# Output biases added to x by GpSimd, and mask logits in two products of rank 64, in a two-layer adaLN kernel

## The chip, the cores and the metric

The program runs on 8 cores of one Trainium2 chip (two dies of four cores). Each core takes 2 of the 16 sequences, so there is nothing to exchange between cores. The metric is the device time in microseconds of the slowest core. Before the change it was 128.64 us, the median of 3 runs (128.59 to 128.97).

## The reference

x is 16 sequences of 256 tokens by 128 features, all in float32. Two adaLN layers follow one another, each with an attention-like and a feed-forward sublayer: four sublayers of the form

```
h = layernorm(x) * (1 + c) + s
x = x + gate * sublayer(h)
```

Scale c, shift s and gate come from a small product of the sequence's condition vector; the gate keeps its sign and has a size of at least 0.25. The kernel calls the sublayers SCAN, CHOOSE, ATTEND and GELU.

```
SCAN    g = sigmoid(h @ Wg + bg);  H_t = (1 - g_t) * H_{t-1} + g_t * h_t;  y = H @ Wout.T + bout
CHOOSE  lr = h @ m1                       (128 -> 64)
        mask_logits = lr @ m2 + mb        (64 -> 8 groups of 64)
        pick = argmax of each group of 64
        y = relu(h @ w1[pick]) @ w2[pick] + b2
ATTEND  16 heads of 64 with rotary embedding, causal softmax, output product; no bias
GELU    y = gelu(h @ U1 @ V1 + b1) @ U2 @ V2 + b2
```

Four biases matter here: bout, mb, and the two named b2 (CHOOSE's and GELU's).

## The kernel before

Each core holds its 2 sequences ("rows" r = 0, 1) as two tiles each of 128 tokens by 128 features in SBUF. All of x stays there from the load to the store. The program is written engine by engine: every engine (`sync`, `vector`, `gpsimd`, `scalar`, `tensor`) has one list of instructions in a fixed order, and waits on semaphores by count. No scheduler moves anything. So what an engine waits for holds everything behind it.

For each sublayer n and row r the steps are: statistics on VectorE (`find_stats`, `find_moments`, L306 to L317), the reciprocal root on GpSimd (`find_rstd`, L584), normalising on VectorE (`normalise`, L324), transposing on TensorE (`to_d_major`, L845), scale and shift on VectorE or ScalarE (`modulate`, L332 or L715), the sublayer, and at its end the gate (`apply_gate`, L341) and the addition to x (`add_step`, L299), both on VectorE. The gate itself is made by GpSimd (`gate_sign_of`, L589 and L592) and VectorE (`find_gate`, L363).

The opening, SCAN, is a chain: the products for the sigmoid (`find_z`, L864), two sigmoids on ScalarE (L697, L700), `gated_input` (L393) and `scan` (L398) on VectorE, and the output product on TensorE (`scan_out`, L874). Filler products (`keep_warm`, L840) keep TensorE at work while it waits.

Every bias is put into PSUM by a product of its own, ahead of the products that add to it: a stationary tile `ones`, whose first row is 1 and whose others are 0, times a tile that has the bias in its first row. These are `scan_bias` (L868, 256 columns, one for each row), `mask_bias` (L879, 512 columns, one for each of four tiles), `feed_bias` (L910, 256 columns, one for each row) and `down_bias` (L999, the same; its bias is multiplied by the gate first, at L671 on GpSimd). The first:

```
def scan_bias(r):
    pe.matmul(bank[SCAN_Y[r]][:, 0:T], ones[:, :], bout[:, :].unsqueeze(1).to_broadcast([P, NT, D]),
              start=True, stop=False)
```

A float32 product is two instructions in the trace, so a group of "x2" is one product.

CHOOSE multiplies m1 and m2 once (L937, from `m1T` and `m2`), ScalarE copies the result `m12` out of PSUM (L721), and each tile's logits are one product of hT with m12 (`find_logits`, L883). VectorE finds the largest of each group (`find_top`, L372) and compares (`find_hits`, L377). TensorE transposes the hits (`turn_hits`, L896), makes the hidden products (`find_hidden`, L888) and resolves ties (`find_first`, L903); ScalarE copies (L705, L711); VectorE makes `hid` (`pick_hidden`, L385); TensorE makes the output (`feed_out`, L917).

ATTEND is a loop over 16 units of two heads: `project` (L1028), `scores` (L1044), `turn` (L1056, L1061), `weigh` (L1076) and `project_out` (L1102) on TensorE, with rotary embedding and maxima on VectorE and GpSimd (L457 to L478, L620, L629) and exponentials on ScalarE. It begins before CHOOSE of row 1 has ended. GELU is `up` (L994) and `down` (L1007), with the last transposes (L845) of row 1 between the two halves of `down(0)`; at its end `add_gated` (L567) adds PSUM to x.

SyncE issues the loads in order. It waits for `cleared`, the memsets of VectorE (L403 to L408), before the load of the bias row (L277), and the loads behind it wait with it. ScalarE's queue loads the condition, `wg`, `bg` and `bout`, GpSimd's queue `ident` and `woutT`.

## Time and profile before

| | |
|---|---|
| median of 3 runs | 128.64 us (128.59 to 128.97) |
| the profiled execution's own time | 129.64 us |
| its span, slowest core (core 0) | 127.8 us |
| spans of the other cores | 125.0 to 126.7 us |
| granted TensorE clock, mean of each core | 0.999 to 1.000 |
| TensorE busy | 118.2 us, 93% |
| VectorE, ScalarE, GpSimd busy | 87.1, 70.1, 60.3 us |
| loads | 4.86 MB, done by about 22 us |

The profile is of one execution. Its page shows the slowest core; the same trace can be asked for every other core. A row of a timeline gives the start in us from the span's start, the duration in us, the engine, the line of the kernel, the operation and the tensors, and in brackets how long the engine was idle before and what ended that. A piece of the chain of waits gives the start, the length and whose work it is. The names of tensors are shortened: `m` stands for m2 or m12, `b` for several small ones.

### The profile page before, as it was taken

Reading aid. Unit: us, or ns where it says so; the run is one execution under the profiler, and the core shown is the slowest. Engines: PE = TensorE matmul, PEld = TensorE weight load, DVE = VectorE, ACT = ScalarE, POOL = GpSimd, SP = SyncE. Lnnn points to the kernel's source line nnn. Section 1 sums busy time; section 2 is a strip of 40 time slices with the busy share of each in tenths; the row PEclk is TensorE's granted clock in tenths of the full one; section 3 lists DMA queues with packets and bytes.
Section 4 is the critical chain, followed back from the end, with each engine's and each line's share of the span. In section 5 each row is a group of like instructions: output and inputs, shape, how many; then the busy total and the mean of one; then the engine's idle time right before and its main releaser. Section 6 shows DMA issues by size and latency. Waiting matters only on the chain.

```text
span 127.8 us, 2512 instructions; the slowest of 8 cores (125.0 to 127.8 us)
## 1 busy us (share of the span) xinstructions
PE 118.2 (93%) x772; PEld 86.2 (67%) x772; DVE 87.1 (68%) x348; ACT 70.1 (55%) x218; POOL 60.3 (47%) x64
## 2 busy tenths in 40 slices
PE   5989979999999988799999999999999997969991
PEld 1545746876585855576886787688678765748991
DVE  6545668655779779986787669869766983914411
ACT  3122570373126626757855865685586576954450
POOL 4243170202434919968597867487588750000200
PEclk9999999999999999999999999999999999999999
DMA  3588997000000000000000000000000000000011
GB/s 77 109 209 249 283 294 297 12 0 0 0 0 0 0 0 5 3 0 3 0 3 5 0 0 0 5 0 3 3 0 5 0 0 0 0 0 5 0 44 41
DMA packets 3459, 5.28 MB, mean 41 GB/s; under 512 B 979, under 2 KB 2389, under 8 KB 3446
## 3 DMA queue, kind: packets, MB, share of 16 engines
q1 hardware_dynamic: 2948, 4.99, 13.3%
q0 software_dynamic: 64, 0.13, 0.6%
q8 instruction: 6, 0.10, 0.4%
q10 hardware_dynamic: 434, 0.00, 0.2%
q14 instruction: 7, 0.06, 0.1%
HBM read 4.86 MB, written 0.26 MB: 40 GB/s over the span
## 4 chain that ended last, share of the span: by engine, by line
PE 78%; DVE 7%; DMA 5%; ACT 4%; issue 3%; SPq 1%; POOL 1%; DVEq 0%; ACTq 0%
PE bank L1028 10%; PE bank L1076 10%; PE bank L1044 9%; PE bank L1014 7%; PE bank L1056 7%; PE bank L1102 6%; DMA x<-in_x_dram 5%; PE bank L883 3%; PE bank L888 3%; PE bank L1007 3%; PE bank L917 3%; PE bank L994 3%; PE bank L1061 3%; ACT turned L752 2%; PE bank L879 2%
## 5 line engine op out<-in xcount | busy, mean ns | idle before, releaser
L620 POOL TENSOR_TENSOR rope_b<-rope_s,rope_tab 128x512 f32<-128x512 f32 x16 | 20.4, 1273 | 18.4 <-DVE rope_s L457 16.6
L584 POOL TENSOR_TENSOR rstd<-var_eps,minus_half 128x2 f32<-128x2 f32 x8 | 5.9, 740 | 32.6 <-DVE var_eps L317 32.5
L629 POOL TENSOR_TENSOR qk<-rope_a,rope_b 128x512 f32<-128x512 f32 x15 | 19.1, 1276 | 1.2
L752 ACT ACTIVATE turned<-bank 128x512 f32<-128x512 f32 x32 | 17.4, 596 | 2.7 <-PE bank L1061 2.5
L1028 PE MATMUL bank<-hT,w_attn 128*128 128x256 f32 x64 | 16.7, 383 | 1.1 <-DVE rope_a L460 1.1
L1076 PE MATMUL bank<-turned,val 128*64 128x256 f32 (+1 forms) x128 | 13.9, 338 | 1.6 <-ACT turned L752 1.6
L761 ACT ACTIVATE probs<-bank,nmax 128x256 f32<-128x256 f32 x32 | 15.4, 481 | 0.0
L1044 PE MATMUL bank<-qk 64*128 64x128 f32 (+1 forms) x128 | 14.8, 350 | 0.1
L478 DVE CUSTOM_DVE_ANT_0 bank<-bank,causal 128x256 f32<-128x256 f32 x32 | 14.8, 464 | 0.0
L1076 PEld LDWEIGHTS bank<-turned,val 128*64 128x64 f32 x128 | 8.0, 136 | 8.9 <-issue 6.7
L759 ACT ACTIVATE probs<-bank,nmax 128x128 f32<-128x128 f32 x32 | 11.8, 370 | 3.8 <-DVE nmax L478 3.8
L1056 PE MATMUL bank<-ident,probs 128*128 128x128 f32 x96 | 13.2, 273 | 0.0
L1028 PEld LDWEIGHTS bank<-hT,w_attn 128*128 128x128 f32 x64 | 11.0, 190 | 2.5 <-DVE rope_s L457 1.3
L773 ACT ACTIVATE val<-bank 128x256 f32<-128x256 f32 x12 | 4.6, 383 | 14.5 <-PE bank L1014 14.5
L1044 PEld LDWEIGHTS bank<-qk 64*128 64x128 f32 x128 | 8.4, 186 | 5.5 <-issue 4.1
L457 DVE STREAM_SHUFFLE rope_s<-bank 128x512 f32<-128x512 f32 x16 | 11.7, 729 | 0.0
L476 DVE CUSTOM_DVE_ANT_0 bank<-bank,causal 128x128 f32<-128x128 f32 x32 | 9.4, 294 | 2.9 <-PE bank L1044 2.9
L1056 PEld LDWEIGHTS bank<-ident,probs 128*128 128x128 f32 x96 | 11.0, 141 | 0.4 <-issue 0.3
L460 DVE TENSOR_TENSOR rope_a<-bank,rope_tab 128x512 f32<-128x512 f32 x16 | 10.8, 675 | 0.0
L1014 PE MATMUL bank<-w_attn,hT 128*128 128x256 f32 (+1 forms) x28 | 10.5, 458 | 0.0
L505 DVE TENSOR_TENSOR oT<-bank,turned 128x256 f32<-128x256 f32 x16 | 6.7, 419 | 3.7 <-PE bank L1076 3.7
L457 DVE LOAD_MASK_SELECT rope_s<-bank x16 | 0.2, 14 | 11.8 <-PE bank L1028 11.7
(117 smaller groups left out, 228.5 us busy)
## 6 DMA issues: line engine op xcount, KB each, us to landing
w_attn<-in_w_attn_dram SPq DMA_DIRECT2D x3, 512.0 KB, 8.2
wmod<-in_wmod_dram SPq DMA_DIRECT2D x4, 192.0 KB, 7.1
w<-in_w_dram SPq DMA_DIRECT2D x2, 256.0 KB, 6.7
rope_tab<-in_rope_dram SPq DMA_DIRECT2D x1, 512.0 KB, 9.0
woT<-in_woT_dram SPq DMA_DIRECT2D x1, 512.0 KB, 11.3
x<-in_x_dram SPq DMA_DIRECT2D x2, 128.0 KB, 4.4
out_dram<-x SPq DMA_DIRECT2D x2, 128.0 KB, 1.7
m<-in_m_dram SPq DMA_DIRECT2D x1, 128.0 KB, 7.6
```

The source lines that it names most:

```text
L457: dve.stream_shuffle(rope_s[:, u % 2, :], project_bank(u)[:, :], SWAP).then_inc(swapped, 1)
L478: dve.tensor_tensor_reduce(s[:, P:3 * P], s[:, P:3 * P], causal[:, :], -1.0, FAR, ALU.add, ALU.min, nmax[:, h % 4, 1:2]).then_inc(nmax_don ...
L620: pool.tensor_tensor(rope_b[:, u % 2, :], rope_s[:, u % 2, :], rope_tab[:, 2:4, :].rearrange("p a t -> p (a t)"), ALU.mult)\
L629: pool.tensor_tensor(qk[:, u % QK_DEPTH, :], rope_a[:, u % 2, :], rope_b[:, u % 2, :], ALU.add)\
L752: act.activation(turned[:, h % 4, :], turn_bank(u, side)[:, :], ACT.Copy).then_inc(turned_out, 1)
L759: act.activation(probs[:, h % 4, 0:P], s[:, 0:P], ACT.Exp, bias=nmax[:, h % 4, 0:1], scale=-1.0, accum_out=rsum[:, h % 4, 0:1])
L761: act.activation(probs[:, h % 4, P:3 * P], s[:, P:3 * P], ACT.Exp, bias=nmax[:, h % 4, 1:2], scale=-1.0, accum_out=rsum[:, h % 4, 1:2]).th ...
L1014: return pe.matmul(psum, hT[:, r, tok], w_attn[:, 2, cols], start=True, stop=True)
L1028: last = pe.matmul(project_bank(u)[:, i * T:(i + 1) * T], w_attn[:, i, cols], hT[:, r, :], start=True, stop=True)
L1044: last = pe.matmul(score_bank(h)[:, at], pair[:, queries], pair[:, keys], start=True, stop=True)
L1056: pe.transpose(turn_bank(u, side)[:, cols], probs[:, h % 4, cols], ident[:, :])
L1076: last = pe.matmul(weigh_bank(u)[side, kt * P:T], val[:, t, kt, head * DH:(head + 1) * DH], turned[:, h % 4, 2 * kt * P:(2 + kt) * P], sta ...
```

## The change

- `scan_bias`, `mask_bias`, `feed_bias`, `down_bias`, the product of m1 and m2, its copy, and the tiles `ones`, `bout`, `b2_gated`, `m12` are gone. The products that added to a bias now start their groups themselves.
- The three output biases come as one tile, [1, 3, 128] in memory, which ScalarE's queue writes to all 128 partitions. GpSimd multiplies it by the gate (`gate_bias`) and adds the product to x in place (`add_bias`, one for each row), once xn has been made from x. `add_step`, and `add_gated` of GELU, wait for that as well.
- The mask logits are two products: `reduce_h` makes the 64 values of lr for both tiles of a row, ScalarE copies them into `hm` (`hm_out`), and `find_logits` multiplies `hm` by `m2_bias`, whose row 64 is mb; row 64 of hm is 1 and the rows behind are 0.
- `find_gate(SCAN)` stands ahead of `gated_input(0)`, one filler product is added, and the loads of m1 and m2_bias take the place of those of m1T, m2 and the bias row.

```diff
...
             sp.dma_start(row_tiles(1), a["x"][:, NT:2 * NT, :]).then_inc(s_x[1], 16)
-            for dst, name in ((m1T, "m1T"), (m2, "m2")):
-                sp.dma_start(dst[0:DH, :], a[name]).then_inc(s_m12, 16)
+            sp.dma_start(full(m1), a["m1"]).then_inc(s_mask_w, 16)
             sp.wait_ge(cleared, 1)
-            sp.dma_start(bias[0:1, :], a["bias"]).then_inc(s_bias, 16)
+            sp.dma_start(m2_bias[0:RANK_MASK + 1, :], a["m2_bias"]).then_inc(s_mask_w, 16)
             load_modulation(CHOOSE)
...
             sp.dma_start(full(w2), a["w2"]).then_inc(s_w2, 16)
-            for dst, name in ((u1T, "u1T"), (v1, "v1"), (u2T, "u2T"), (v2, "v2"), (b1, "b1"), (b2, "b2")):
+            for dst, name in ((u1T, "u1T"), (v1, "v1"), (u2T, "u2T"), (v2, "v2"), (b1, "b1")):
                 sp.dma_start(full(dst), a[name]).then_inc(s_rank_w, 16)
...
             engine.wait_ge(each["gated"][r], nth("gated", n))
+            if n in BIASED:
+                engine.wait_ge(each["biased"][r], nth("biased", n))
             engine.tensor_tensor(row_tiles(r), row_tiles(r), step[:, r, :, :], ALU.add).then_inc(each["x"][r], 1)
...
             dve.memset(minus_half[:, :], -0.5)
-            dve.memset(ones[:, :], 0.0)
-            dve.memset(bout[:, :], 0.0)
-            dve.memset(bias[:, :], 0.0)
-            dve.memset(m1T[DH:, :], 0.0)
-            dve.memset(m2[DH:, :], 0.0)
-            dve.memset(b2_gated[:, :, :], 0.0).then_inc(cleared, 1)
-            dve.wait_ge(cleared, 1)
-            dve.memset(ones[0:1, :], 1.0).then_inc(consts_set, 1)
+            dve.memset(m2_bias[RANK_MASK:, :], 0.0).then_inc(cleared, 1)
+            dve.memset(hm[RANK_MASK:, :, :], 0.0).then_inc(cleared, 1)
+            dve.wait_ge(cleared, 2)
+            dve.memset(hm[RANK_MASK:RANK_MASK + 1, :, :], 1.0).then_inc(consts_set, 1)
             dve.wait_ge(s_x[0], 16)
...
             find_moments(SCAN, 1)
+            find_gate(SCAN)
             gated_input(0)
             scan(0)
-            find_gate(SCAN)
             normalise(SCAN, 1)
...
                     dve.wait_ge(each["y"][r], nth("y", n))
+                    dve.wait_ge(each["biased"][r], nth("biased", n))
                 dve.tensor_tensor(row_tiles(r), row_tiles(r), psum.rearrange("p (j d) -> p j d", j=NT), ALU.add)\
...
+
+            def gate_bias(n):
+                pool.wait_ge(gate_done, n + 1)
+                pool.tensor_tensor(bias_gated[:, BIASED.index(n), :, :], gate[:, n, :, :],
+                                   bias[:, BIASED.index(n), :].unsqueeze(1).to_broadcast([P, ROWS, D]), ALU.mult)\
+                    .then_inc(bias_gate_in, 1)
+
+            def add_bias(n, r):
+                pool.wait_ge(bias_gate_in, BIASED.index(n) + 1)
+                pool.wait_ge(each["xn"][r], nth("xn", n))
+                pool.tensor_tensor(row_tiles(r), row_tiles(r),
+                                   bias_gated[:, BIASED.index(n), r, :].unsqueeze(1).to_broadcast([P, NT, D]), ALU.add)\
+                    .then_inc(each["biased"][r], 1)
...
             find_rstd(SCAN, 1)
+            pool.wait_ge(s_bias, 16)
+            gate_bias(SCAN)
+            add_bias(SCAN, 0)
+            add_bias(SCAN, 1)
             pool.wait_ge(s_ident, 16)
...
             find_rstd(CHOOSE, 1)
+            gate_bias(CHOOSE)
+            add_bias(CHOOSE, 0)
+            add_bias(CHOOSE, 1)
             find_rstd(ATTEND, 0)
...
                 if u == PAIRS + 7:
-                    for r in range(ROWS):
-                        pool.tensor_tensor(b2_gated[0:1, r, :], b2[:, :], gate[0:1, GELU, r, :], ALU.mult)\
-                            .then_inc(b2_gate_in, 1)
+                    gate_bias(GELU)
             find_rstd(GELU, 0)
+            add_bias(GELU, 0)
             find_rstd(GELU, last_row)
+            add_bias(GELU, last_row)
...
             act.activation(silu_gate[:, :, :], cT[:, :, :], ACT.Sigmoid).then_inc(silu_gated, 1)
-            act.wait_ge(cleared, 1)
-            act.dma_start(bout[0:1, :], a["bout"]).then_inc(s_scan_b, 16)
+            act.dma_start(bias[:, :, :], a["bias"].to_broadcast([P, 3, D])).then_inc(s_bias, 16)
...
+            def hm_out(r):
+                act.wait_ge(L[CHOOSE]["hm_ps"][r], 1)
+                act.wait_ge(consts_set, 1)
+                act.activation(hm[0:RANK_MASK, r, :], bank[5][0:RANK_MASK, 0:T], ACT.Copy)\
+                   .then_inc(L[CHOOSE]["hm"][r], 1)
+
...
             scan_gates(0)
-            act.wait_ge(m12_ps, 1)
-            act.activation(m12[:, :], bank[5][:, :], ACT.Copy).then_inc(m12_copied, 1)
             act.wait_ge(each["xT"][1], nth("xT", SCAN))
...
             act.activation(unused[:, :], ident[:, 0:1], ACT.Exp)
+            hm_out(0)
             hits_out(0, 0, 0)
...
             modulate(CHOOSE, 1, bank[0][:, 0:T])
+            hm_out(1)
             act.wait_ge(uv_ps, 2)
...
-            def scan_bias(r):
-                pe.matmul(bank[SCAN_Y[r]][:, 0:T], ones[:, :], bout[:, :].unsqueeze(1).to_broadcast([P, NT, D]),
-                          start=True, stop=False)
-
...
                     last = pe.matmul(bank[SCAN_Y[r]][:, j * P:(j + 1) * P], scanned[:, r, j * P:(j + 1) * P], woutT[:, :],
-                                     start=False, stop=(j == NT - 1))
+                                     start=True, stop=True)
                 last.then_inc(each["y"][r], 1)
-            def mask_bias(r, j):
-                pe.matmul(bank[1 + 2 * r + j][:, :], ones[:, :], bias[:, 0:F], start=True, stop=False)
+            def reduce_h(r):
+                pe.wait_ge(each["h"][r], nth("h", CHOOSE))
+                pe.matmul(bank[5][0:RANK_MASK, 0:T], m1[:, :], hT[:, r, :], start=True, stop=True)\
+                  .then_inc(L[CHOOSE]["hm_ps"][r], 1)
             def find_logits(r, j):
-                pe.wait_ge(each["h"][r], nth("h", CHOOSE))
-                pe.matmul(bank[1 + 2 * r + j][:, :], hT[:, r, j * P:(j + 1) * P], m12[:, :], start=False, stop=True)\
+                pe.wait_ge(L[CHOOSE]["hm"][r], 1)
+                pe.matmul(bank[1 + 2 * r + j][:, :], hm[:, r, j * P:(j + 1) * P], m2_bias[:, :], start=True, stop=True)\
                   .then_inc(L[CHOOSE]["logits"][r], 1)
...
-            def feed_bias(r):
-
-                pe.matmul(bank[FEED_Y[r]][:, 0:T], ones[:, :], bias[:, F:F + D].unsqueeze(1).to_broadcast([P, NT, D]),
-                          start=True, stop=False)
-
...
                         last = pe.matmul(bank[FEED_Y[r]][:, j * P:(j + 1) * P], hid[:, r, c, j * P:(j + 1) * P], w2[:, c, :],
-                                         start=False, stop=(c == FC - 1 and j == NT - 1))
+                                         start=(c == 0 and j == 0), stop=(c == FC - 1), skip_group_check=True)
                 if half == 1:
...
             find_z(0)
-            pe.wait_ge(consts_set, 1)
-            pe.wait_ge(s_scan_b, 16)
-            scan_bias(0)
-            pe.wait_ge(s_m12, 32)
-            pe.matmul(bank[5][:, :], m1T[:, :], m2[:, :], start=True, stop=True).then_inc(m12_ps, 1)
             pe.wait_ge(s_scan_w, 16)
...
             to_d_major(SCAN, 1, halves(bank[0]))
-            pe.wait_ge(s_bias, 16)
-            mask_bias(0, 0)
             pe.wait_ge(gate_copied, 2)
...
             modulation_products(ATTEND)
-            pe.wait_ge(m12_copied, 1)
-            keep_warm(5, 1)
+            keep_warm(5, 2)
             to_d_major(CHOOSE, 0, halves(bank[4]))
             modulation_products(GELU)
+            pe.wait_ge(s_mask_w, 32)
+            reduce_h(0)
+            pe.wait_ge(L[SCAN]["keep"][1], 1)
+            scan_out(1)
+            pe.wait_ge(L[SCAN]["keep"][0], 1)
             find_logits(0, 0)
-            pe.wait_ge(L[SCAN]["keep"][0], 1)
-            mask_bias(0, 1)
             find_logits(0, 1)
-            pe.wait_ge(L[SCAN]["keep"][1], 1)
-            scan_bias(1)
-            scan_out(1)
             pe.wait_ge(narrow, 1)
...
             find_first(0, (1, 2))
-            pe.wait_ge(s_rank_w, 96)
+            pe.wait_ge(s_rank_w, 80)
             low_rank(5, 0)
             pe.wait_ge(L[CHOOSE]["picked"][0], 1)
-            feed_bias(0)
             pe.wait_ge(s_w2, 16)
...
             feed_out(0, 1)
-            pe.wait_ge(each["gated"][1], nth("gated", SCAN))
-            mask_bias(1, 0)
             to_d_major(CHOOSE, 1, halves(bank[0]))
...
             low_rank(4, 1)
+            pe.wait_ge(uv_copied, 1)
+            reduce_h(1)
+            pe.wait_ge(each["gated"][1], nth("gated", SCAN))
             find_logits(1, 0)
             pe.wait_ge(uv_copied, 2)
-            mask_bias(1, 1)
             find_logits(1, 1)
...
-
-            def down_bias(r):
-                pe.wait_ge(b2_gate_in, r + 1)
-                pe.matmul(bank[DOWN_Y[r]][:, 0:T], ones[:, :], b2_gated[:, r, :].unsqueeze(1).to_broadcast([P, NT, D]),
-                          start=True, stop=False)
...
                         last = pe.matmul(bank[DOWN_Y[r]][:, j * P:(j + 1) * P], hid[:, r, c, j * P:(j + 1) * P],
-                                         uv2_gated[:, r, c, :], start=False, stop=(c == FC - 1 and j == NT - 1))
+                                         uv2_gated[:, r, c, :], start=(c == 0 and j == 0), stop=(c == FC - 1),
+                                         skip_group_check=True)
                 if c == FC - 1:
...
             pe.wait_ge(L[CHOOSE]["hid"][1], 2)
-            feed_bias(1)
             for half in range(2):
...
             project_out(UNITS - 1)
-            down_bias(0)
             up(0)
-            down_bias(1)
             down(0, range(0, 2))
...
```

How the order moved, at two places. In the rows that follow, a line's number is that of its own kernel.

TensorE between the transposes of CHOOSE's row 0 (xn, ident) and the first transposed hits, before. `m,hT` are the logits, `bias,ones` and `bout,ones` the bias products, `woutT,scanned` is scan_out(1):

```order
L845 MATMUL bank<-ident,xn 128x128 x2
L824 MATMUL bank<-silu,wmod 128x2 x2
L883 MATMUL bank<-m,hT 128x512
L879 MATMUL bank<-bias,ones 128x512
L883 MATMUL bank<-m,hT 128x512
L868 MATMUL bank<-bout,ones 128x256
L874 MATMUL bank<-woutT,scanned 128x128 x2
L896 MATMUL bank<-ident_bf,hits 128x128 x4
```

The same place now. `hT,m` is reduce_h(0), `m_bias,hm` are the logits of both tiles:

```order
L858 MATMUL bank<-filler 128x512 x2
L863 MATMUL bank<-ident,xn 128x128 x2
L842 MATMUL bank<-silu,wmod 128x2 x2
L894 MATMUL bank<-hT,m 64x256
L888 MATMUL bank<-woutT,scanned 128x128 x2
L899 MATMUL bank<-m_bias,hm 128x512 x2
L912 MATMUL bank<-ident_bf,hits 128x128 x4
```

Three bias products are gone from here, scan_out(1) has moved ahead of the logits, and reduce_h stands before both.

GpSimd in the opening, before: the sign of SCAN's gate, rstd of row 1, and the conversion of ident:

```order
L589 TENSOR_SCALAR gate_raw<-gate_raw 128x256
L592 TENSOR_SCALAR gate_sign<-gate_raw 128x256
L584 TENSOR_TENSOR rstd<-var_eps,minus_half 128x2
L604 CAST ident_bf<-ident 128x128
L584 TENSOR_TENSOR rstd<-var_eps,minus_half 128x2
```

Now, from the sign of the gate on:

```order
L582 TENSOR_SCALAR gate_raw<-gate_raw 128x256
L585 TENSOR_SCALAR gate_sign<-gate_raw 128x256
L577 TENSOR_TENSOR rstd<-var_eps,minus_half 128x2
L590 TENSOR_TENSOR bias_gated<-gate,bias 128x256
L597 TENSOR_TENSOR x<-x,bias_gated 128x256 x2
L614 CAST ident_bf<-ident 128x128
L577 TENSOR_TENSOR rstd<-var_eps,minus_half 128x2
```

Three operations of 128x256 stand between rstd of row 1 and the conversion.

## Rows read from the trace of the kernel before

**Rows 1.** The page, part 1: busy us (share of the span) and instructions.

```profile
PE 118.2 (93%) x772; PEld 86.2 (67%) x772; DVE 87.1 (68%) x348; ACT 70.1 (55%) x218; POOL 60.3 (47%) x64
```

**Rows 2.** Spans and granted clock of the cores.

```profile
core 0: 127.8 us, clock 1.000
...
core 7: 126.3 us, clock 1.000
```

**Rows 3.** Chain of waits, core 0, in order of time: start us, us, what.

```profile
1.63 6.23 DMA x<-in_x_dram
...
11.27 1.71 PE bank L937 x2
...
19.29 0.86 PE bank L879 x2
...
21.01 0.43 PE bank L868 x2
...
21.89 0.22 PE bank L896 x4
...
23.03 0.22 PE bank L896 x4
...
26.55 0.63 PE bank L910 x2
...
45.48 0.88 PE bank L1044 x8
```

**Rows 4.** Timelines of core 0 around the choice's logits: start us, us, instructions.

```profile
18.17 1.12 PE L883 MATMUL bank<-m,hT 128*128 128x512 f32 x2 [0.37 <-DVE hT L332]
...
20.05 0.69 DVE L377 TENSOR_TENSOR hits<-bank,top 128x512 bf16<-128x512 f32 x1
...
15.52 0.38 ACT L692 ACTIVATE gate_raw<-bank 128x256 f32<-128x256 f32 x1 [0.74 <-PE bank L833]
```

**Rows 5.** The last 11 us of core 0: chain piece, then TensorE's and VectorE's timeline.

```profile
117.00 0.43 PE bank L999 x2
...
120.32 0.38 PE L845 MATMUL bank<-ident,xn 128*128 128x128 f32 x2
...
119.27 0.60 DVE L324 TENSOR_SCALAR xn<-x,mean_var,rstd 128x128 f32<-128x128 f32 x2 [0.81 <-POOL rstd L584]
```

**Rows 6.** Timeline of core 7, 6.9 to 13.2 us, all engines.

```profile
7.67 0.19 POOL L600 TENSOR_SCALAR minus_bg<-bg 128x1 f32<-128x1 f32 x1 [2.23 <-DMA bg<-in_bg_dram]
...
8.70 0.67 PE L864 MATMUL bank<-hT,wg 128*128 128x256 f32 x2 [1.63 <-DVE hT L332]
...
9.20 0.59 PE L868 MATMUL bank<-bout,ones 128*128 128x256 f32 x2
9.37 0.71 POOL L584 TENSOR_TENSOR rstd<-var_eps,minus_half 128x2 f32<-128x2 f32 x1
...
9.64 1.02 PE L937 MATMUL bank<-m,m1T 128*128 128x512 f32 x2
...
9.98 0.43 DVE L393 TENSOR_TENSOR gh<-g,hT 128x256 f32<-128x256 f32 x1 [1.04 <-ACT g L697]
...
10.51 0.69 DVE L398 TENSOR_TENSOR_SCAN scanned<-keep,gh 128x256 f32<-128x256 f32 x1
...
11.35 0.68 PE L874 MATMUL bank<-woutT,scanned 128*128 128x128 f32 x4 [0.69 <-DVE scanned L398]
...
12.60 0.43 DVE L299 TENSOR_TENSOR x<-x,step 128x256 f32<-128x256 f32 x1
```

**Rows 7.** VectorE beside GpSimd, core 0: two timelines, two lines' durations min/median/max.

```profile
49.64 0.84 DVE L317 TENSOR_SCALAR var_eps<-mean_var 128x2 f32<-128x2 f32 x1
...
49.18 1.27 POOL L629 TENSOR_TENSOR qk<-rope_a,rope_b 128x512 f32<-128x512 f32 x1
...
L363 DVE SCALAR_TENSOR_TENSOR gate<-gate_size,gate_sign x4: 401/418/758, 12.2 to 79.7; 128x256 f32<-128x256 f32 x4
...
L299 POOL TENSOR_TENSOR x<-x,step x1: 734/734/734, 98.0 to 98.0; 128x256 f32<-128x256 f32 x1
```

More of the change, by code:

```diff
@@ L29 @@
 GATE_FLOOR = 0.25
-BIAS_ROWS = F + D
+RANK_MASK = 64
 FAR = 3e38
@@ L37 @@
 SCAN, CHOOSE, ATTEND, GELU = range(4)
+BIASED = (SCAN, CHOOSE, GELU)
 V_COLS = 256
@@ L91, in program @@
         woutT = sb("woutT", [P, D])
-        bout = sb("bout", [P, D])
-        ones = sb("ones", [P, P])
-        bias = sb("bias", [P, BIAS_ROWS])
-        m1T = sb("m1T", [P, D])
-        m2 = sb("m2", [P, F])
-        m12 = sb("m12", [P, F])
+        m1 = sb("m1", [P, RANK_MASK])
+        m2_bias = sb("m2_bias", [P, F])
+        hm = sb("hm", [P, ROWS, T])
+        bias = sb("bias", [P, 3, D])
+        bias_gated = sb("bias_gated", [P, 3, ROWS, D])
         w1 = sb("w1", [P, F])
@@ L108, in program @@
         uv2 = sb("uv2", [P, FC, D])
-        b2 = sb("b2", [1, D])
-        b2_gated = sb("b2_gated", [P, ROWS, D])
         woT_gated = sb("woT_gated", [P, PAIRS, D])
@@ L160, in program @@
         s_wg = sem("scan_gate_loaded")
-        s_bias = sem("bias_rows_loaded")
+        s_bias = sem("output_biases_loaded")
         s_scan_w = sem("scan_output_weight_loaded")
-        s_scan_b = sem("scan_output_bias_loaded")
-        s_m12 = sem("mask_weights_loaded")
+        s_mask_w = sem("mask_weights_loaded")
         s_choose_w = sem("choice_weights_loaded")
@@ L186, in program @@
         narrow = sem("bf16_constants")
-        m12_ps = sem("mask_weight_in_psum")
-        m12_copied = sem("mask_weight_copied")
+        bias_gate_in = sem("gated_biases")
         uv_ps = sem("low_rank_products_in_psum")
@@ L192, in program @@
         uv2_gate_in = sem("low_rank_output_gated")
-        b2_gate_in = sem("low_rank_bias_gated")
         def phase(tag, *names):
@@ L200, in program @@
                    ("stats", "aggr", "eps", "rstd", "xn", "xT", "h", "gated", "x")}
-        COUNTED["y"] = (SCAN, CHOOSE, GELU)
+        COUNTED |= {"y": BIASED, "biased": BIASED}
         each = {n: by_row(n) for n in COUNTED}
@@ L208, in program @@
             SCAN: phase("scan", "z", "g", "keep", "gh", "scanned"),
-            CHOOSE: phase("choose", "logits", "top", "hits", "hitsT_ps", "hitsT", "first", "picked", "hidden", "hid"),
+            CHOOSE: phase("choose", "hm_ps", "hm", "logits", "top", "hits", "hitsT_ps", "hitsT", "first", "picked", "hidden", "hid"),
             ATTEND: phase("attend", "v_ps", "v"),
@@ L809, in _ @@
             act.activation(unused[:, :], ident[:, 0:1], ACT.Gelu_apprx_tanh)
-            act.wait_ge(s_rank_w, 96)
+            act.wait_ge(s_rank_w, 80)
             for r in range(ROWS):
@@ L1194 @@
         "woutT": i["L0_attn_Wout"].T,
-        "bias": np.concatenate([i["L0_ffn_mb"].reshape(F), i["L0_ffn_b2"]]).reshape(1, -1),
-        "b2": i["L1_ffn_b2"].reshape(1, D),
-        "bout": i["L0_attn_bout"].reshape(1, D),
-        "m1T": i["L0_ffn_m1"].T,
-        "m2": i["L0_ffn_m2"].reshape(DH, F),
+        "bias": np.stack([i["L0_attn_bout"], i["L0_ffn_b2"], i["L1_ffn_b2"]]).reshape(1, 3, D),
+        "m1": i["L0_ffn_m1"],
+        "m2_bias": np.concatenate([i["L0_ffn_m2"].reshape(RANK_MASK, F), i["L0_ffn_mb"].reshape(1, F)]),
         "w1": i["L0_ffn_w1"].reshape(D, F),
```

## The prediction

> **What bounds the kernel now.** I read the page's first part, then the spans of all cores, then the chain of waits, and last, engine by engine, the stretches that the change touches. TensorE is busy for 93% of the span [rows 1]; VectorE, ScalarE and GpSimd have time left, so the first question is what of TensorE's work lies on the chain. The profiled execution took 129.64 us with a span of 127.8 on core 0 [rows 2], so 1.84 us lie around it; the median of the runs is 128.64, which is a span of 126.8, near the 126.3 of core 7. Core 0 was unlucky twice: the second row of x landed 6.23 us after its issue, and its products ran at the slow level of the clock until about 13 us (the 128x512 product of m1T and m2 took 1.71 us in its chain [rows 3], on core 7 1.02 for the same pair, drain included [rows 6]; two such passes at full rate take 0.86 in the chain [rows 3]). So I read the opening on core 7 and the rest, which is alike on all cores, on core 0.
>
> The opening is a chain of dependent steps: x lands, h, z, the sigmoids, gh, the scan, y, the gate, the addition to x. TensorE waits there for the scan [rows 6]. From about 19 us on TensorE is the chain, piece after piece, and the bias products lie in it [rows 3]. Between them stand the choice's reduction and comparison on VectorE, with little slack: hits of tile 0 end at 20.74 and are turned at 21.89; those of tile 1 are turned at 23.03 [rows 3, 4].
>
> **Bias and m1T·m2 products that go.** On the chain of core 0 from 19 to 46 us these were mask_bias 0.86 three times (the one at 19.29 [rows 3] and two like it in row 1; the fourth ran early, in slack), scan_bias(1) 0.43, feed_bias 0.63 and, for row 1, 0.43: 4.07 us. Each reduce_h brings back 0.43 (half of a 128x512 product's 0.86), 0.86 for both, so TensorE alone would save 3.2. It can't, since logits now wait for a relay: a product, its drain, ScalarE's copy, another product.
>
> *Row 0.* Before, the logits product began when hT was there, 18.17, and took 1.12 for 0.86 of streaming, so 0.26 is fill and drain [rows 4]. Now reduce_h ends at 18.17+0.26+0.43=18.86; the copy takes 0.38 by the nearest row, a 128x256 copy from PSUM [rows 4], so 19.27; scan_out(1), 0.44, lies beside it. Logits run to 19.3+0.26+0.86=20.4. From the logits' end to the end of the hits it was 19.29 to 20.74, 1.45 [rows 3, 4], so turn_hits(0,0) comes at 21.9: the gain of 1.3 from the two products is gone, and VectorE is late next. Top and hits of tile 1 (0.69 each, 0.72 apart) follow without a pause, 1.44 later, at 23.3, where it was 23.03: 0.3 lost. feed_bias's 0.63 then comes off; hid follows the later hits, and feed_out(0) ends only about 0.1 earlier than before.
>
> *Row 1.* mask_bias(1,0) 0.86 goes; reduce_h 0.43 and about 0.5 for drain, copy and restart come: no change for top(1,0). mask_bias(1,1) 0.86 goes, but next comes the transpose of xn for the attention, which VectorE makes after top(1,0), as in the order of before: 0.4 of it is left. With feed_bias(1) 0.43 the second scores product (45.48 before [rows 3]) is 0.8 to 0.9 earlier. Bounds: 0.6 if every relay costs 0.1 more, 1.3 if half of the waits aren't there. I take **−0.9**. The attention's loop then shifts as a whole.
>
> **Tail.** down_bias goes twice, 0.43 each [rows 5]. TensorE would reach the last transpose 0.86 sooner than 120.32, but xn for it is ready at 119.87 on a chain that no bias product feeds (the last attention output, statistics, rstd, xn [rows 5]); so half is left: **−0.4**, bounds 0.35 and 0.86. Here the transpose stands before down(0,2:4) in TensorE's order and holds it. GpSimd's gate_bias(GELU) (0.73) takes the place of two b2_gated rows at 102.5 and is over before rstd matters; add_bias(GELU,r) runs while TensorE works: nothing, at most 0.1.
>
> **The three new GpSimd operations of the first layer.** gate_bias(SCAN), add_bias(0), add_bias(1) are 128x256 tensor_tensor; one of that form took 734 ns [rows 7], so 2.2 us. They stand behind rstd of row 1, which ends at 10.08 on core 7, and ahead of ident_bf and rstd of the next layer. They fall exactly on VectorE's gh, scan, xn and addition to x, 9.98 to 13.03 [rows 6]. They aren't free there: var_eps, 0.17 us elsewhere, took 0.84 when issued at 49.64 inside GpSimd's operation of 49.18 to 50.45, and the gate's product, 0.40 and 0.42 elsewhere, took 0.76 once (at 79.7, inside a GpSimd operation) [rows 7]. So either engine can be held to the end of the other's operation. On core 7: gh runs to 10.4; gate_bias gets in behind it, to 11.1, and the scan, due at 10.51, starts then: +0.6. y's product and the gate follow; add_bias(0) takes its turn beside the scan or xn; add_bias(1), which needs xn(1), meets the addition to x: 0.4 more. That is +1.0 if the biases have landed by 10.2. If they land at 10.8, the scan is through, only the additions collide, and +0.3 to +0.9 remains. Upper end: three operations at 0.73 less overlap, 1.2; lower end 0, if they fit between. I take **+0.8**: bg, the load before the biases on the same queue, landed just before 7.67 [rows 6], and the bias load is bigger.
> By the Trainium skill ("SBUF — State Buffer", Who interferes with whom) a VectorE instruction with two inputs in SBUF, or one in a two-port mode, and a GpSimd instruction that reads SBUF exclude each other for a whole instruction. The two held rows agree. By it alone this term would be +1.0 and the sum 128.3.
>
> **What costs nothing.** find_gate(SCAN) moves ahead of gh, into VectorE's wait for g (1.04 us idle [rows 6]); afterwards it held only xn(1), while y decided at 12.03. Fewer memsets and an earlier issue of SyncE's loads help only cores that don't wait for x, and the slowest do; the 192 KB that ScalarE's queue now writes could delay x's landing: bounds −0.3 and +0.5 (the landings of 5.71 on core 7's chain and 6.23 on core 0 differ by that much), I take 0. The m1T·m2 product and its copy go; on core 7 they ended before the scan.
>
> **Sum:** −0.9 −0.4 +0.8 = −0.5 us. On the profiled execution 129.64 becomes 129.1; on the median 128.64 it gives **128.1**.
>
> **Rivals.**
> *A: the GpSimd operations hide.* The biases come at a good moment and the term is 0.1: 128.64−1.3+0.1=127.4. For it: VectorE's gh at 9.98 wasn't slowed by GpSimd's rstd [rows 6]. Against: the two held rows.
> *B: no net change.* Full collision (+1.15), 0.7 instead of 0.9, 0.35 at the end: 128.7.
> *C: slower through TensorE's clock.* On core 7 TensorE's only work between 7.1 and 11.3 was z, scan_bias and m1T·m2, 2.3 us in all; now z alone is left, 0.67 us, and the scan is later by 0.6. That removed work kept it busy. Core 0 shows what a slow engine costs: 1.71 against 0.86 [rows 3]. If on any one of eight cores the level falls there, or rises later than before, reduce_h, scan_out and the two logits products of row 0 (0.43+0.44+1.72=2.6 us) run at half rate: +2.6, of which VectorE's waits hide 0.7 and a rise half way some 0.5: 128.1+1.4=129.5. It decides from the point at which one core is still slow at 18 us; the slowest core is the time. For it: core 0 was still at the slow level at 12.9 although its fillers had begun at 1.4. Against: core 7 sat idle for 1.63 us before z [rows 6] and kept its rate.
> The Trainium skill ("TensorE: Matmul & The Clock Gate", Why this matters for your kernels) warns of gaps between bursts of matmuls, after which the clock is back at its lower level; no row of before shows such a fall.
> *D: the biases land late.* Past 11.2 on core 7 every microsecond is one on the addition to x; at 12: 128.9. ScalarE issues them at about 4, and bg needed 6 us.
>
> **How the numbers follow.** 0.3% of 128.64 is 0.39 us, about what a measurement here can tell from no change. Forecast 128.1: 0.40, of which 0.30 is faster by more than that and 0.10 the same. A 0.20, all faster. B 0.17: 0.13 same, 0.04 slower. C 0.18 and D 0.05, slower. So 0.50 faster, 0.23 same, 0.27 slower. The range goes from A with some luck in x's landing, 127.2, to C with most of its price, 129.9. The forecast's own range is 127.6 to 128.6.
>
> **What would show it.** Right: on warm cores the scan of row 0 or the addition to x recorded longer than 0.69 or 0.43, with GpSimd's L590 or L597 under it; turn_hits(0,0) waiting for hits; 0.8 to 0.9 less from the hT of CHOOSE row 0 to the second scores product; a wait for xn ahead of the last transpose. Wrong: the opening as short as before (A), products of twice the length after 14 us on some core (C), POOL waiting for the bias load (D).

## The result, and the profile after

| | before | after |
|---|---|---|
| median of 4 runs each | 128.68 us (128.59 to 128.97) | 132.47 us (131.84 to 133.65) |
| the profiled execution and its span | 129.64 and 127.8 us | 131.84 and 130.0 us |

The ratio is 1.0302 (95%: 1.0223 to 1.038): the change makes the kernel 3.9 us slower. Executions in the chip's slower state, which every kernel sometimes meets, are left out of the ratios here and below. The forecast was 128.1 us, faster, with 129.9 as the upper end of its range: wrong in sign and size.

The page of the changed kernel, slowest core (core 5): busy times, TensorE's granted clock in 40 slices of 3.25 us, and the issue of the bias load (KB, us to landing). They answer to [rows 1].

```profile
PE 116.4 (90%) x755; PEld 84.1 (65%) x755; DVE 87.5 (67%) x344; ACT 70.5 (54%) x219; POOL 66.3 (51%) x71
...
PEclk9999555999999999999999999999999999999999
...
bias<-in_bias_dram ACTq DMA_DIRECT2D x1, 192.0 KB, 8.0
```

TensorE is busy for 1.8 us less, and the span is 2.2 us longer. The clock row has three slices at half rate, 13 to 23 us, where before had none. The load took 8.0 us.

Spans and mean granted clock of the cores, to be read beside [rows 2]:

```profile
core 0: 129.0 us, clock 0.960
core 1: 127.8 us, clock 1.000
...
core 5: 130.0 us, clock 0.961
...
core 7: 129.9 us, clock 0.961
```

Seven of eight cores are at 0.958 to 0.961, and the eighth has the shortest span. 0.04 of 130 us, at a loss of one half, is some 10 us at the lower level (1.2 in place of 2.4 GHz). The chain of waits of core 5 goes through all of it (start us, us, what):

```profile
10.09 2.03 issue
12.15 0.72 POOL bias_gated L590
...
12.95 0.73 POOL x L597
...
13.78 0.87 DVE x L295
...
19.01 1.08 PE bank L894 x2
20.09 1.15 PE bank L888 x4
21.25 1.72 PE bank L899 x2
...
22.99 0.70 DVE top L368
...
24.56 0.38 PE bank L912 x4
...
48.02 0.88 PE bank L1042 x8
```

GpSimd waits 2 us ("issue" there; its timeline below names the bias load), then makes the gated bias and adds it to row 0, and only then may VectorE add the sublayer's step to x. Later reduce_h, scan_out and the logits run at half rate: reduce_h takes 1.08 us for its 256 columns, the drain included, where [rows 6] have 0.59 (L868), and 512 columns of the logits take 1.72 in the chain, where [rows 3] have 0.86 (L879). Timelines of cores 5 and 7 (start us, us, instructions, idle before and what ended it):

```profile
12.15 0.72 POOL L590 TENSOR_TENSOR bias_gated<-gate,bias 128x256 f32<-128x256 f32 x1 [1.97 <-DMA bias<-in_bias_dram]
...
11.97 0.72 POOL L590 TENSOR_TENSOR bias_gated<-gate,bias 128x256 f32<-128x256 f32 x1 [2.98 <-DMA bias<-in_bias_dram]
...
13.60 0.86 DVE L295 TENSOR_TENSOR x<-x,step 128x256 f32<-128x256 f32 x1 [2.26 <-POOL x L597]
...
10.12 0.68 PE L888 MATMUL bank<-woutT,scanned 128*128 128x128 f32 x4 [1.99 <-DVE scanned L394]
...
12.54 1.22 PE L882 MATMUL bank<-hT,wg 128*128 128x256 f32 x2 [0.21 <-ACT hT L727]
15.74 0.98 PE L842 MATMUL bank<-silu,wmod 128*128 128x2 f32 x4 [1.98 <-DVE modT L350]
...
20.86 2.75 PE L899 MATMUL bank<-m_bias,hm 128*128 128x512 f32 x4
```

The first row is core 5's, the rest core 7's. TensorE's z of row 1 (1.22 in place of 0.67) is its first product at half rate. It idles 1.99 us ahead of scan_out, where before idled 0.69 [rows 6], and 1.98 more for modT, which VectorE makes behind the late addition to x. The windows of core 7 (stretch, us; busy and instructions of PE, PEld, DVE, ACT, POOL; granted clock, DMA share, GB/s):

```profile
9.00:11.00 2.00, 0.68 (x4) 0.52 (x4) 1.46 (x5) 0.02 (x1) 0.00 (x0) 1.00 0.64 57
11.00:13.00 2.00, 1.79 (x11) 1.60 (x12) 0.34 (x1) 1.08 (x3) 0.95 (x2) 0.84 0.98 317
13.00:15.00 2.00, 0.76 (x2) 0.04 (x1) 1.34 (x3) 1.22 (x4) 1.61 (x3) 0.50 1.15 295
...
21.00:23.00 2.00, 2.00 (x4) 0.74 (x3) 0.22 (x1) 0.00 (x0) 0.00 (x0) 0.60 0.76 303
```

Core 7 of before and after, stage by stage, each from the start of one group to the start of the next on TensorE's timeline (before's starts: 8.70, 11.35, 15.50, 20.20, 43.90; after's: 7.47, 10.12, 17.39, 24.35, 47.74):

| stage | before | after | |
|---|---|---|---|
| z of row 0 to scan_out(0) | 2.65 | 2.65 | |
| to the transpose of CHOOSE row 0 | 4.15 | 7.27 | +3.1: 2.7 the late addition to x, 0.4 fillers at half rate |
| to turn_hits(0,0) | 4.70 | 6.96 | +2.3: 1.9 the half rate, 0.4 the new form of the logits |
| to the second scores product | 23.70 | 23.39 | -0.3 |
| to the end of the span | 82.4 | 82.2 | -0.2, down_bias |

The stage to turn_hits(0,0) is split by core 1, which was at full rate there and took 5.07 for it. z of row 0 began 1.2 us sooner here, so the span grew by 3.6. So rivals C (the clock) and D (the late load) both came true, at once.

### The profile page after: what moved, and what is told of

Its sections match the earlier page's. It is cut to its first block, busy times and chain, and to the rows that moved or that the text cites. A ratio compares the mean times of both kernels' runs of the same rounds, so it can differ in the third digit from the quotient of the medians.

```text
span 130.0 us, 2501 instructions; the slowest of 8 cores (127.8 to 130.0 us)
## 1 busy us (share of the span) xinstructions
PE 116.4 (90%) x755; PEld 84.1 (65%) x755; DVE 87.5 (67%) x344; ACT 70.5 (54%) x219; POOL 66.3 (51%) x71
## 4 chain that ended last, share of the span: by engine, by line
PE 70%; DVE 10%; issue 5%; DMA 5%; ACT 4%; POOL 3%; ACTq 1%; DVEq 0%; POOLq 0%
PE bank L1026 10%; PE bank L1074 9%; PE bank L1042 9%; PE bank L1012 7%; PE bank L1054 7%; PE bank L1100 6%; DMA bg<-in_bg_dram 5%; PE bank L928 3%; PE bank L904 3%; PE bank L1059 3%; PE bank L899 2%; ACT turned L770 2%; PE bank L1004 2%; PE bank L863 2%; PE bank L996 1%
## 5 line engine op out<-in xcount | busy, mean ns | idle before, releaser
L1042 PE MATMUL bank<-qk 64*128 64x128 f32 (+1 forms) x128 | 14.8, 350 | 0.1
L449 DVE LOAD_MASK_SELECT rope_s<-bank x16 | 0.2, 14 | 11.5 <-PE bank L1026 11.4
```

What stands on the lines that cost most here:

```text
L449: dve.stream_shuffle(rope_s[:, u % 2, :], project_bank(u)[:, :], SWAP).then_inc(swapped, 1)
L1042: last = pe.matmul(score_bank(h)[:, at], pair[:, queries], pair[:, keys], start=True, stop=True)
```

## The experiments

Two theories of my own, each with a stage of that table. **K**: the removed work kept TensorE's clock up. **L**: the addition to x waits for the biases. The ratios below are to before, timed in the same rounds; times are ratios on 128.7 us, and about 0.4 us is what they can tell, a full microsecond where the interval is wide.

**Fillers behind z (e1).**

```diff
             find_z(0)
+            keep_warm(5, 6)
```

> The changed kernel with six filler products behind z of row 0, 1.3 us of work where scan_bias and m1T*m2 stood. Theory K (TensorE's clock falls because the opening lost that work; price some 2.2 us: on core 7 reduce_h to turn_hits takes 5.53 where 3.55 stood, and fillers and transposes before it 0.5 more): granted clock 1.00 on all cores, logits products 1.9 in place of 2.8, 132.5 - 2.2 = 130.3. Theory L (the time went to the addition to x, which waits for the bias load, and this late addition also leaves TensorE idle 1.9 us for modT): the clock still falls behind that second gap, 132.3.

Measured: 1.0307 (1.0251 to 1.0364), no gain; K as stated failed. But the trace parts the cores. Three kept the clock at 1.00, five fell to 0.961 to 0.987. TensorE's timeline, core 0, then core 2:

```profile
13.39 0.70 PE L882 MATMUL bank<-hT,wg 128*128 128x256 f32 x2 [0.21 <-ACT hT L727]
16.78 0.99 PE L842 MATMUL bank<-silu,wmod 128*128 128x2 f32 x4 [2.69 <-DVE modT L350]
...
13.07 0.70 PE L882 MATMUL bank<-hT,wg 128*128 128x256 f32 x2 [0.21 <-ACT hT L727]
14.26 0.58 PE L842 MATMUL bank<-silu,wmod 128*128 128x2 f32 x4 [0.49 <-DVE modT L350]
```

Where the biases landed late (core 0: GpSimd's L590 starts at 13.01, core 2's at 9.70), TensorE idled 2.69 us for modT and its next group ran at half rate. The four cores with L590 at 11.39 or later all fell; of the other four only core 1 did, for a shorter time and without that gap. So L makes a gap of its own, and K's and L's prices don't simply add.

**SCAN's bias left out (e2).**

```diff
-BIASED = (SCAN, CHOOSE, GELU)
+BIASED = (CHOOSE, GELU)
...
-            gate_bias(SCAN)
-            add_bias(SCAN, 0)
-            add_bias(SCAN, 1)
```

> The changed kernel without SCAN's bias: its three GpSimd operations and the wait of the addition to x for them are left out (bout is not added; the bias load stays, and is waited for by CHOOSE's). Theory L: the wait of 0.75 us (core 5) to 2.26 us (core 7) goes, and the clock stays up as TensorE no longer waits for modT: 128.3. Theory K: the gap behind z is as before, so the clock falls at about 12 us all the same; only the wait goes: 130.9, granted clock 0.96 on most cores. A third theory, that the collisions of VectorE with GpSimd cost as forecast (0.8) and the rest is clock: 131.7.

Measured: 1.0244 (1.0197 to 1.029), 131.8. This kernel, like e3, e11 and e12 below, does not add bout. Granted clock 0.948 to 0.973 on all eight cores with nothing late: the gap behind z (1.98 us idle on core 0) is enough. L alone as the cause of the fall is out. The third theory's 131.7 fits better than K's 130.9. Leaving SCAN's bias out by itself buys 0.7, which is inside the intervals of the two kernels.

**Both (e3).** The two edits above together.

> Both edits together (six filler products behind z of row 0; SCAN's bias left out, bout is not added). If K and L between them hold the whole loss: 128.64 - 0.33 (tail) - 0.3 (turn_hits to the second scores product) = 128.0, clock 1.00. If something else takes part (x landing later behind the 192 KB load, a relay costlier than forecast): 129 or more.

Measured: 1.0108 (1.0075 to 1.014), 130.1: 2.5 us back, where the two alone gave 0 and 0.7. Not all: on four cores the clock fell late, at 15 to 18 us, after the place where mask_bias(0,0) had stood. Core 4's logits took 3.38 us; on core 0, which kept 1.00, 1.95.

**The mask logits alone (e4), and with fillers (e9).** Kernel before, every output bias still by its product; m1T·m2 and the mask_bias products go, reduce_h, hm_out and m2_bias come. e9 adds:

```diff
             scan_bias(0)
+            keep_warm(5, 4)
...
             to_d_major(SCAN, 1, halves(bank[0]))
+            keep_warm(5, 4)
```

> The kernel before with the mask logits in two products alone; every output bias still goes by its product, scan_bias among them, and m1T*m2 and its copy are gone. K: the gap behind z of row 0 is now 1.5 us idle where 0.7 stood; if that lets the clock fall, granted clock 0.96 and about 130.5. If scan_bias's 0.43 us is enough to keep it, 128.6 - 0.3 = 128.3. L says nothing of a loss here: 128.3 with the clock at 1.00.

> The kernel with the mask logits alone in two products, which took 133.8 us with the clock down on seven of eight cores in its profile, with four fillers (0.86 us) where m1T*m2 stood and four where mask_bias(0,0) stood. K: the clock stays at 1.00 and what is left is the relay's own price, which warm cores of other kernels show as 0.35 to 0.4 more from the transpose of CHOOSE row 0 to turn_hits(0,0), and 0.2 more from there to the second scores product: 128.7 + 0.6 = 129.3. If the two-product form is slow for another reason, it stays above 132.

Measured: e4 1.0404 (1.0377 to 1.0432), 133.9, slower than the whole change, with the clock at 0.961 to 0.987 on seven of eight cores of its profile although scan_bias(0) stood; e9 1.0152 (1.0113 to 1.0191), 130.7, the clock at 0.999 to 1.000 on every core. Eight fillers, work that computes nothing, are worth 3.2 us; which of the two places needs them no run tells. Both kernels are dearer than expected. One thing in it is mine and not the change's: hm's memsets were added to all of before's, so VectorE starts on x at 4.79 (core 7; 3.67 before), and z of row 0 starts at 8.55 or 9.54, to 0.01, on 15 of their 16 cores; on the mean of the cores that is 0.9 (e4) and 0.7 (e9) later than before. How much of the time that is was not measured. e4's larger miss is in the clock, which costs 3.2 here and not the 2.2 of my expectation.

**CHOOSE's and GELU's biases alone (e5).** The kernel before, with feed_bias and down_bias replaced as in the change (b2_gated's memset, 0.27 us on VectorE, goes with them).

> The kernel before, with CHOOSE's and GELU's biases alone moved to GpSimd; scan_bias, mask_bias and m1T*m2 stay. Nothing of TensorE's work between z and the logits changes, so by K the clock stays at 1.00; no GpSimd operation stands in the opening, so by L nothing waits. What is left is feed_bias twice (turn_hits to the second scores product: 0.06 in row 0, 0.43 in row 1) and down_bias (0.33): 128.7 - 0.8 = 127.9. A theory that the moved biases themselves cost (collisions in the body, the load of 128 KB delaying x): 128.7 or more.

Measured: 0.9951 (0.9929 to 0.9974), -0.6: as expected, within 0.2. This part of the change is good.

**All output biases, mask logits as before (e6).**

> The other half of the change: all three output biases by GpSimd, the mask logits as before with m1T*m2 and mask_bias. K: scan_bias is gone behind z, m1T*m2 (0.86) stays, so the gap there is between before's and the changed kernel's; mask_bias(0,0) keeps its place. If the late addition (L) by itself lets the clock fall, granted clock 0.96 and 131.5; if the kept products hold it, only the wait for the biases shows, 0.8 to 2.3 us less the 0.8 gained in the body: 129.5.

Measured: 1.0076 (1.004 to 1.0113), 129.7, as the second value of the expectation has it. In its profile gate_bias(SCAN) began at 8.89 to 11.30; the four cores where it began at 11.00 or later fell to 0.984 to 0.987 late in the stretch, the four where it began by 10.62 kept 0.999 or 1.000.

**Fillers everywhere (e7); and SCAN's bias loaded early (e8).**

```diff
             find_z(0)
+            keep_warm(5, 8)
...
             to_d_major(SCAN, 1, halves(bank[0]))
+            keep_warm(5, 4)
...
             find_z(1)
+            keep_warm(5, 6)
```

e8 further has:

```diff
             act.dma_start(bg[:, :], a["bg"].to_broadcast([P, 1])).then_inc(s_wg, 16)
+            act.dma_start(bias[:, 0, :], a["bias"][:, 0, :].to_broadcast([P, D])).then_inc(s_bias0, 16)
```

> The changed kernel with fillers wherever TensorE is idle or lost work up to the logits: 8 behind z of row 0, 4 where mask_bias(0,0) stood, 6 behind z of row 1. K: the clock stays at 1.00 on all cores though the addition to x is still late, and the wait is the whole rest: 130.5. If the clock falls all the same: 132.5.

> As the one before, and SCAN's bias (64 KB of the 192) is a load of its own, issued by ScalarE right behind bg at about 2 us, ahead of its table load; CHOOSE's and GELU's stay where they were. L: it lands before 10 us, the addition to x waits for GpSimd by 0.5 or less, and against the kernel with the same fillers 1 to 1.5 us come back: 129.2. If the loads share what bandwidth there is and an earlier issue only moves the lateness to x: no gain, 130.5.

Measured: e7 1.0156 (1.0096 to 1.0216), 130.7. In its profile seven cores kept 1.000; core 2, the slowest, fell at about 19 us, to 0.987. Windows of core 7, for the stretches shown above:

```profile
9.00:11.00 2.00, 1.75 (x12) 0.97 (x10) 1.90 (x5) 0.25 (x1) 0.95 (x3) 1.00 0.99 296
11.00:13.00 2.00, 1.52 (x12) 1.05 (x11) 1.93 (x4) 0.57 (x1) 1.77 (x3) 1.00 0.84 240
```

So the fillers take 3.9 - 2.0 = 1.9 us off the whole change, a lower bound for K's price, as the slowest core had still fallen. e8: 1.0144 (1.0091 to 1.0197), 0.15 less, not the 1 to 1.5 expected. Core 3 shows one reason, VectorE and then GpSimd:

```profile
9.32 1.03 DVE L395 TENSOR_TENSOR_SCAN scanned<-keep,gh 128x256 f32<-128x256 f32 x1
10.27 0.94 DVE L321 TENSOR_SCALAR xn<-x,mean_var,rstd 128x128 f32<-128x128 f32 x2
...
11.74 0.62 DVE L296 TENSOR_TENSOR x<-x,step 128x256 f32<-128x256 f32 x1
...
9.88 0.99 POOL L598 TENSOR_TENSOR x<-x,bias_gated 128x256 f32<-128x256 f32 x1
```

The biases are in time (only core 1 of the eight still waited for GpSimd, 0.42 us), and these three VectorE instructions are longer than 0.69, 0.60 and 0.43, what they take in [rows 5, 6] and on unheld cores, the GpSimd one too (0.72). The wait was traded for collisions. The rest of the miss is taken up at the end of the next section.

**Everything left out but the collisions (e11, e12).** e11 is e7 without SCAN's bias (and 2 fillers for the 6). e12 puts three GpSimd operations back at that place, of the same form, which nobody waits for (their tile's memset, 0.33 us, is over before x lands):

```diff
             find_rstd(SCAN, 1)
+            pool.wait_ge(gate_done, 1)
+            pool.tensor_tensor(spare_gated[:, :, :], gate[:, SCAN, :, :],
+                               gate_sign[:, SCAN, 0, :].unsqueeze(1).to_broadcast([P, ROWS, D]), ALU.mult).then_inc(spare_set, 1)
+            for r in range(ROWS):
+                pool.wait_ge(spare_set, 2 + r)
+                pool.wait_ge(each["xn"][r], nth("xn", SCAN))
+                pool.tensor_tensor(spare[:, :, :], spare[:, :, :],
+                                   spare_gated[:, r, :].unsqueeze(1).to_broadcast([P, NT, D]), ALU.add).then_inc(spare_set, 1)
```

> The changed kernel without SCAN's bias (bout is not added) and with fillers in all three places (8 behind z of row 0, 4 where mask_bias(0,0) stood, 2 more behind z of row 1). It closes the account: neither clock nor wait nor collision is left. K and L together, with the relay at +0.4, the body at -0.3 and the tail at -0.33: 128.5, clock 1.00. With six fillers behind z alone it was 130.2, with the clock down on four cores in its profile. If it stays at 130, a fourth cause is open, for which the landing of x (z of row 0 starts later) is the candidate.

> The kernel with fillers in three places and without SCAN's bias (0.9978 of before), with three GpSimd operations of the removed ones' form, engine and place put back, 128x256 each, which read the gate and write tiles that nobody reads; no engine waits for them or for a load. It prices the collisions alone. Collision theory (the forecast's +0.8; the kernel with the early bias load shows the scan at 1.03 in place of 0.69, xn 0.94 in place of 0.60, the addition to x 0.62 in place of 0.42): scan_out(0) to the transpose of CHOOSE row 0 grows from 4.15 to 4.9, z to scan_out(0) by up to 0.6: 128.4 + 1.0 = 129.4. Wait theory (only the waits for the load and for GpSimd's order cost): 128.4 to 128.6, and the three VectorE rows stay at 0.69, 0.60 and 0.42.

Measured: e11 0.9978 (0.9942 to 1.0013), 128.4, clock 1.000 on every core: the account closes, and no fourth cause is needed. e12 1.0054 (1.0023 to 1.0085), 129.4: three operations that nobody needs cost 1.0 us. VectorE and GpSimd of core 0:

```profile
9.78 1.00 DVE L392 TENSOR_TENSOR gh<-g,hT 128x256 f32<-128x256 f32 x1
10.88 1.02 DVE L397 TENSOR_TENSOR_SCAN scanned<-keep,gh 128x256 f32<-128x256 f32 x1
...
9.78 0.72 POOL L614 TENSOR_TENSOR spare_gated<-gate,gate_sign 128x256 f32<-128x256 f32 x1
10.58 0.79 POOL L619 TENSOR_TENSOR spare<-spare,spare_gated 128x256 f32<-128x256 f32 x1
```

gh and the scan take 1.00 and 1.02 where they take 0.43 and 0.69 [rows 6]: 0.9 together, and z to scan_out(0) is 3.57 on this core in place of 2.65. The Trainium skill ("SBUF — State Buffer", Who interferes with whom) has a VectorE instruction with two inputs in SBUF and a GpSimd instruction that reads SBUF exclude each other for a whole instruction. The trace agrees: gh began in the same 0.01 us as GpSimd's 0.72 and lasted 0.57 longer than alone. No row shows the moment of the hand-over.

**A version that beats both (e10).** e5, and SCAN's bias by GpSimd for row 1 alone, behind the cast of `first`; row 0 keeps its product in TensorE's wait for the scan.

```diff
+            pool.wait_ge(s_out_bias, 16)
+            gate_bias(SCAN)
+            add_bias(SCAN, 1)
             find_rstd(CHOOSE, 1)
...
-            scan_bias(1)
             scan_out(1)
```

> The kernel with CHOOSE's and GELU's biases on GpSimd (0.9951 of before), and SCAN's bias of row 1 there too, behind the cast of first; row 0 keeps scan_bias(0), which fills TensorE's wait for the scan. By K and L a bias on GpSimd is worth something only where TensorE is the bound: scan_bias(1) stands ahead of turn_hits(0,0), where removing it alone moved the start of turn_hits by 0.42 of which 0.33 lasted to the second scores product: 128.0 - 0.33 = 127.7, clock 1.00. Rival: gate_bias and add_bias(1), 1.5 us on GpSimd, hold VectorE's top or hits of tile 0 or delay CHOOSE's rstd of row 1: 128.1 or more.

Measured: 0.9918 (0.9893 to 0.9943), 127.6 us, clock 1.000 on every core of its profile. TensorE's timeline of core 3:

```profile
17.62 1.12 PE L907 MATMUL bank<-m,hT 128*128 128x512 f32 x2 [0.37 <-DVE hT L336]
...
20.74 0.39 PE L920 MATMUL bank<-ident_bf,hits 128*128 128x128 bf16 x4
```

From the logits to turn_hits it is 3.12 us, 3.55 before: scan_bias(1)'s 0.43. The times alone don't show this last step, since the intervals of e5 and e10 overlap. VectorE's top and hits beside GpSimd's two operations keep their 0.69.

## Why the prediction was wrong, step by step

Two steps failed: TensorE's clock, which the sum had at nothing, and the landing of the biases, on which the +0.8 rested. The -0.9 for the bias products was mis-sized as well. The runs split the change like this, in us against before, when the clock is taken away first and SCAN's bias second:

| | forecast | measured | from |
|---|---|---|---|
| logits, body and tail | -1.3 | -0.3 | e11 |
| SCAN's bias on GpSimd | +0.8 | +2.3 | e7 less e11 |
| TensorE's clock | 0 | +1.9 | the change less e7 |
| sum | -0.5 | +3.9 | |

The order matters. Taken away first, with the clock still down, SCAN's bias is worth 0.7 (the change less e2), and the clock behind it 3.4 (e2 less e11). The 4.2 of the two together does not depend on the order, the line between them does, since a late addition to x can itself bring the clock down (e1, core 0).

- **"-0.9" for the bias products** should have been about 0. Row 0: from hT to turn_hits(0,0) I had no change. Core 1, at full rate by then, has 18.45 to 22.34, 3.89, where before had 3.55 (18.17 to 21.72 on its timeline): +0.3. Half of that is in the forecast's own rows: its 21.9 is a timeline's time and was set beside the chain's 21.89, where the timeline has 21.72. Row 1: from feed_out(0) to turn_hits(1,0) it was 8.72 on core 5 before and is 8.91 now, +0.2 where I had -0.4. Up to the logits it is 4.46 in place of 4.03, where I had no change, and from there 4.45 in place of 4.69, 0.24 less where I had 0.4. The two rows of after, core 5:

```profile
34.25 1.95 PE L899 MATMUL bank<-m_bias,hm 128*128 128x512 f32 x4 [0.56 <-ACT hm L733]
...
36.64 0.44 PE L863 MATMUL bank<-ident,xn 128*128 128x128 f32 x2 [0.44 <-DVE xn L320]
```

  1.29 us of products less, but TensorE waits 0.56 for the relay and 0.44 for xn, which VectorE makes between two reductions. Both waits were in the forecast; reduce_h, its drain and the relay's wait put 1.2 between the transpose and the logits (2.60 in place of 1.39), where I had 0.93. feed_bias came as forecast: 0.07 in row 0, 0.43 in row 1.
- **"-0.4" in the tail**: 10.29 us from the last weigh to the end of down(1) became 9.96, -0.33; the last transpose now waits 0.32 us for xn, as foreseen. Right, though just outside my lower bound of 0.35.
- **"+0.8" for the collisions**: the mechanism and its size hold, +1.0 in e12, which is what I gave for biases that land by 10.2. In the changed kernel they didn't land by then: GpSimd's L590 began at 9.85 to 12.15. The 11.2 I gave for core 7 is 2.5 us behind its z of row 0; by that measure six of eight cores were late, by 0.25 to 2.0 us. I gave this (D) a chance of 0.05, though the rows ahead of it had said that bg, 0.5 KB on the same queue, took 6 us; 192 KB issued 2 us later could hardly be sooner than 10. The point from which it decides was right, and its price of 1 us per us nearly: core 7, 2.0 late, waited 2.26 us for GpSimd, and its addition to x then took 0.86 in place of 0.43.
- **The clock (C)** had a chance of 0.18 and a price of 1.4; it cost 1.9 to 3.4, by the order above. The 1.4 took 0.7 off for VectorE's waits and 0.5 for a rise half way; on core 7 the stage with the logits lost 1.9 and the fillers before it 0.4, and the clock rose only at about 22.6 us, in the second logits product. "Core 7 sat idle for 1.63 us before z and kept its rate" was the row that misled me. One gap with busy stretches around it said nothing of a stretch from 7 to 11 us with only z and scan_out in it. "It decides from the point at which one core is still slow at 18 us": seven were.
- **C and D were priced as alternatives.** They are coupled: a late addition to x is a late modT, a second gap for TensorE (e1, core 0), and in that gap the rate falls even where fillers had closed the first. The range ended where C alone does.
- **"What costs nothing: the m1T·m2 product goes."** It was off the chain, and work in its place held the clock: scan_bias(0) without m1T·m2 and mask_bias(0,0) didn't (e4), fillers in both their places did (e9), and fillers behind z alone kept the clock at 1.00 on all eight cores up to 13 us, where the changed kernel had fallen on seven (e1). The cover that should have been named was TensorE's own wait for the scan.
- "x landing 0": z of row 0 began at 7.13 to 8.93 us, before at 7.44 to 9.23. Right.

The Trainium skill ("TensorE: Matmul & The Clock Gate", Why this matters for your kernels) warns of gaps between bursts of matmuls. The trace agrees, with gaps of 1.98 and 2.69 us ahead of the fall. The length of one gap doesn't decide it, though: in e8 core 0 idled for 3.02 us ahead of z, had eight fillers behind it, and kept 1.00. I had set the warning aside because no row of before showed a fall; before's products stood in the gaps.

Open: e8 should have regained what e7 waits beyond e12's collisions (2.0 - 0.7 = 1.3 us) and regained 0.15 on the slowest core, within intervals that are 1.2 us wide. The spans of the cores say more. The median core's span, averaged over executions, is 1.8 us longer than before's in e7, 1.1 in e8 and 0.6 in e12, so of the 1.2 between e7 and e12 0.7 came back there. The slowest core doesn't show it, because in three of the four executions of e8 it is one whose clock had fallen to 0.987. In the profiled one that is core 6: the second row of x reached VectorE at 9.48, TensorE idled for 3.72 us ahead of z, and its clock was down from 11.4 to 14.8 us. Whether the earlier load held up x is not shown: VectorE's first instruction on that row began at 5.90 to 9.48 by core, in e7 at 5.82 to 8.66. Nor was any order tried in which the first gap is closed by real work.

## What to carry to other kernels

A product that fills a wait of TensorE is not free to remove: ask for each one what TensorE does in the microseconds around it, and put fillers in its place before you time the rest. Move a bias off TensorE where TensorE is the bound (feed_bias, down_bias, scan_bias(1): 1.1 us here), and leave it where TensorE waits anyway (scan_bias(0)). A new load that is needed within 10 us of the start has to be priced by its slowest neighbour on the same queue, and the wait it makes has to be followed to every engine behind it.

## What the runs showed that I had not expected

- The fall lasts. In the changed kernel it began at 11 to 13 us and ended at 21 to 23, though TensorE was busy again from 16 us (1.84 of 2 us busy from 17 to 19, core 7). Core 4 was busy for 7.84 of the 8 us from 13 to 21 and stayed at 0.50.
- The granted clock reads 1.00 on a core whose products start at half rate: core 1 after has clock 1.000, with z at 1.19 and 1.22 us until 16 us. There the lengths of the products show the slow start and the granted clock doesn't.
- VectorE and GpSimd hold each other both ways: 0.72 to 0.99 on GpSimd, 0.43 to 1.00 on VectorE, for 128x256 float32 operations in SBUF.
